# Attention: copies of the stacked operands in two halves of 512 tokens, with semaphores of their own

### What does this kernel compute?

```python
scores = jnp.einsum('bhsl,bhtl->bhst', q_lat, c) / sqrt(L)   # layer 0
scores = jnp.where(mask, scores, -jnp.inf)
w = jax.nn.softmax(scores, axis=-1)
oh = jnp.einsum('bhst,bhtd->bhsd', w, v)
...
scores = jnp.einsum('bsnh,btnh->bnst', k, q) / math.sqrt(HEAD_SIZE)   # layer 1
attn = jax.nn.softmax(scores, axis=2)
out = jnp.einsum('bnkq,bknh->bqnh', attn, v)
```

### What was edited?

Each of the 12 copies of a stack becomes two, of 512 tokens each, and each half has a semaphore. For an item the SP queue issues the 12 copies of the first half when `score2` of the item two before it has passed step (1, 3), the eighth of its twelve, and the 12 of the second half when it has passed step (1, 7), the last. TensorE waits for the first half ahead of unit 0 of `score1` and for the second ahead of unit 8, the first unit that reads tokens from 512 on. The wait for the split parts stays ahead of both halves.

```diff
-            def stack(i, p):
-                sp.wait_ge(s_split, i * 6 + 6)
+            def stack(i, p, c):
+                cols = slice(c * QC, (c + 1) * QC)
                 for r, (x, y) in enumerate(((qh, kh), (qh, kl), (ql, kh))):
-                    for part, to in ((x, qs[p]), (y, ks[p])):
+                    for of, to in ((x, qs[p]), (y, ks[p])):
                         for a in range(HP):
-                            src = part[64 * p + HD * a:64 * p + HD * a + HD, :].bitcast(F32)
-                            sp.dma_start(to[HD * r:HD * r + HD, a, :].bitcast(F32), src).then_inc(s_st[p], 16)
+                            src = of[64 * p + HD * a:64 * p + HD * a + HD, cols].bitcast(F32)
+                            sp.dma_start(to[HD * r:HD * r + HD, a, cols].bitcast(F32), src).then_inc(s_st[p][c], 16)
...
-            stack(0, 0)
-            stack(0, 1)
+            sp.wait_ge(s_split, 6)
+            for p in range(2):
+                for c in range(NH):
+                    stack(0, p, c)
             for i in range(1, NI):
+                sp.wait_ge(s_split, i * 6 + 6)
                 for p in range(2):
-                    sp.wait_ge(s_s2, item_base(i, p, N_S2) - N_S2)
-                    stack(i, p)
+                    for c in range(NH):
+                        sp.wait_ge(s_s2, item_base(i - 1, p, N_S2) + HP * STEPS.index((1, 4 * c + 3)) + HP)
+                        stack(i, p, c)
...
+            def stacked(n, u):
+
+                for c in range(NH):
+                    if u == (0, len(S1_UNITS[0]))[c]:
+                        pe.wait_ge(s_st[n % 2][c], n // 2 * (16 * DMAS) + 16 * DMAS)
+
...
-                            if nxt is not None and AHEAD[h] and not AHEAD[h - 1] and s == 2 * h and a == 0:
-                                pe.wait_ge(s_st[nxt[1]], nxt[0] * (16 * DMAS) + 16 * DMAS)
                             if ahead:
+                                stacked(*ahead[0])
                                 score1(*ahead.pop(0))
                     for m, u in ahead:
+                        stacked(m, u)
                         score1(m, u)
```

More of the change, by code:

```diff
@@ L787, in attention @@
     PS1, PS2, POD = (psum[0], psum[1], psum[7], psum[6]), psum[2:5], psum[5]
-    s_st = [sem(f"{name}_stack{p}") for p in range(2)]
+    s_st = [[sem(f"{name}_stack{p}_{c}") for c in range(NH)] for p in range(2)]
     s_res, s_inv, s_div, s_ohi, s_olo = ld.s_res, ld.s_inv, ld.s_div, ld.s_ohi, ld.s_olo
@@ L834, in _ @@
             for p in range(2):
-                sp.wait_ge(s_st[p], NI * 16 * DMAS)
+                for c in range(NH):
+                    sp.wait_ge(s_st[p][c], NI * 16 * DMAS)
             ld.load(sp)
@@ L891, in body @@
                     for q in range(2):
-                        pool.wait_ge(s_st[q], i * (16 * DMAS) + 16 * DMAS)
+                        for c in range(NH):
+                            pool.wait_ge(s_st[q][c], i * (16 * DMAS) + 16 * DMAS)
                     high(i + 1)
@@ L998, in _ @@
             pe.wait_ge(s_init, 6)
-            pe.wait_ge(s_st[0], 16 * DMAS)
             for u in range(N_AHEAD):
+                stacked(0, u)
                 score1(0, u)
```

### What does the profiler show before the change?

How to read it: one execution, slowest core, us unless ns; L and a number is a source line. 1 busy time by engine, 2 the same in 40 slices (tenths; PEclk the granted TensorE clock), 3 DMA queues, 4 the chain that set the end, 5 groups by cost and what they waited for, 6 DMA issues and landing times. The chain is left out here.

```text
span 2114.6 us, 26141 instructions
## 1 busy us (share of the span) xinstructions
PE 1881.0 (89%) x8776; PEld 1326.9 (63%) x8776; DVE 1152.7 (55%) x2599; ACT 797.6 (38%) x1524; POOL 480.6 (23%) x624
## 2 busy tenths in 40 slices
PE   6987999999866999669979999998869999999996
PEld 4564555554645777437855555554648888888885
DVE  5556666666675454365336666664754444444443
ACT  2243566666062555232005666665052111211110
POOL 0002234432502333100002344332501111111110
PEclk8987999999986999889988999999989999999998
DMA  7103344343562666771012434334230000000002
GB/s 281 60 1 90 77 98 108 89 108 81 180 244 79 206 213 206 295 275 42 1 38 60 111 84 108 89 87 138 116 140 0 30 31 30 30 0 30 30 1 80
DMA packets 72622, 209.75 MB, mean 99 GB/s; under 512 B 19121, under 2 KB 19761, under 8 KB 67633
## 3 DMA queue, kind: packets, MB, share of 16 engines
q1 hardware_dynamic: 66256, 187.71, 29.0%
q0 software_dynamic: 6240, 20.45, 2.9%
HBM read 113.48 MB, written 35.65 MB: 71 GB/s over the span
## 5 line engine op out<-in xcount | busy, mean ns | idle before, releaser
L1040 ACT ACTIVATE at_pt<-bank 128x512 f32<-128x512 f32 (+3 forms) x768 | 328.0, 497 | 241.6 <-PE bank L969 241.3
L1076 DVE CUSTOM_DVE_ANT_0 bank<-bank,neg_row 128x128 f32<-128x128 f32 (+3 forms) x512 | 245.0, 510 | 216.4 <-PE bank L934 214.9
L934 PE MATMUL bank<-at_ks,at_qs 96*128 96x512 f32 (+3 forms) x768 | 248.9, 369 | 56.9 <-DMA at_ks<-at_kh 55.5
L959 PE MATMUL bank<-at_pt,at_ve 128*64 128x512 f32 (+3 forms) x1536 | 290.9, 500 | 0.7
L969 PE MATMUL bank<-at_qs,at_ks 128*128 128x512 f32 (+3 forms) x768 | 273.9, 389 | 16.8 <-ACT at_pt L1040 14.2
L969 PEld LDWEIGHTS bank<-at_qs,at_ks 128*128 128x128 f32 x768 | 141.7, 191 | 151.0 <-issue 68.6
L869 POOL TENSOR_SCALAR_AFFINE_SELECT at_pt<-at_pt 128x256 f32<-128x256 f32 x256 | 106.0, 414 | 468.2 <-ACT at_pt L1040 466.5
L1902 PE MATMUL bank<-h_l1b_hi,ffn_whi 128*128 128x512 f32 x512 | 200.0, 391 | 9.8 <-DVE h_l1b_lo L2030 9.8
L934 PEld LDWEIGHTS bank<-at_ks,at_qs 96*128 96x128 f32 x768 | 148.6, 198 | 89.7 <-issue 32.6
L1902 PE MATMUL bank<-h_l1b_hi,ffn_wlo 128*128 128x512 f32 x512 | 199.7, 390 | 0.0
L1902 PE MATMUL bank<-h_l1b_lo,ffn_whi 128*128 128x512 f32 x512 | 199.7, 390 | 0.0
(11 more groups left out here) (315 smaller groups left out, 3311.0 us busy)
## 6 DMA issues: line engine op xcount, KB each, us to landing
moe_wo<-in_L_ffn_wo SPq DMA_DIRECT2D x39, 512.0 KB, 4.2
at_qs<-at_qh SPq DMA_DIRECT2D x128, 128.0 KB, 2.3
at_ks<-at_kh SPq DMA_DIRECT2D x128, 128.0 KB, 2.4
wmod<-in_L_wmod SPq DMA_DIRECT2D x12, 1024.0 KB, 11.1
at_ks<-at_kl SPq DMA_DIRECT2D x64, 128.0 KB, 2.4
at_qs<-at_ql SPq DMA_DIRECT2D x64, 128.0 KB, 2.4
k_l<-inverse SPq DMA_DIRECT2D x64, 128.0 KB, 2.8
moe_wi<-in_L_ffn_wi SPq DMA_DIRECT2D x8, 1024.0 KB, 8.0
```

Source lines behind the costliest of these rows:

```text
L934: nc.tensor.matmul(bank(n, u)[:, 0:cols], qs[n % 2][0:3 * HD, a, q * P:(q + 1) * P], ks[n % 2][0:3 * HD, a, c * QC:c * QC + cols], start=T ...
L959: mm = nc.tensor.matmul(POD[64 * a:64 * a + 64, at:QC], ve[p][:, tb, a, :], pt[s % PTS][:, a, at:QC], start=(tb == 0), stop=(tb == 4 * c + 3))
L1040: nc.scalar.activation(pt[s % PTS][:, a, at:QC], PS2[u % 3][:, at:QC], ACT.Exp).then_inc(s_exp, 1)
L1076: nc.vector.tensor_tensor_reduce(out=here, in0=here, in1=t.neg_row[:, QC - n:QC], scale=-1.0, scalar=3e38, op0=ALU.add, op1=ALU.min, accum ...
```

### What were the times without the change?

| | |
|---|---|
| time, median of 3 | 2116.27 us (2113.18 to 2117.72) |
| the profiled execution | 2116.3 us, span 2114.6 us, granted clock 0.943 |
| PE busy | 1881.0 us (89%) |
| DVE busy | 1152.7 us (55%) |
| ACT busy | 797.6 us (38%) |
| POOL busy | 480.6 us (23%) |
| PE in the attention of layer 0 (170 to 528 us) | 335.63 of 358 us |
| PE in the attention of layer 1 (1105 to 1450 us) | 322.16 of 345 us |
| idle before `score1` (L934), until a copy of the stack landed | 55.5 us in 30 waits |

### What was expected?

TensorE was taken to pace the attention, and SP-queue issue, about 0.63 us a copy, to pace a stack. From 2116 us, +42 for new waits, +6 for openings and -12 for p = 1 stacks gave 2152 us, range 2134 to 2172.

### Did it help?

Change in run time: +2.9%.

The kernel became slower: 2177.81 us (median of 4, 2173.96 to 2181.84) against 2116.99 us for the kernel before on the same chip, a ratio of 1.0288 (95% interval 1.0262 to 1.0315). That is 61 us. The profiled execution has a span of 2174.6 us against 2114.6 us, 60.0 us more.

The account below looks back on a forecast made before the run.

Parts of the forecast that it names:

- Issue time does not shrink with the copy: SP queue: issue takes about 0.63 us a copy whatever its size, so 24 halves take twice the time of 12 copies.
- the one way that the prediction gave for a faster kernel: SP queue: halves cost 0.32 us each, the second lands at the old time, waits go; about 2096 us, chance of faster 0.08.
- The split holds back the even items' first half: Stacks for p = 0: split at 332.44, so first half starts no earlier; second lands at 350.7, wanted at 347.18.
- The sum of the waits: TensorE's waits for stacks in both layers: 2116 + 42 + 6 - 12 = 2152 us.
- +42 us of new waits: Stacks for p = 0: new TensorE wait of 3.5 us in 14 items, 49 us, of which 42 counted.
- +6 us at the two openings: Start of each layer: second half lands 7.6 us behind the first; some 3 us twice, 6 us.
- -12 us for the odd items: Stacks for p = 1: first half starts early, both halves land in time; 14 stacks save 0.86 us each, 12 us.
- the discount from 49 to 42: New waits of p = 0 stacks: 49 us counted as 42, as the other engines' small waits shrink.
- a wait costs only its own length: TensorE in the attention: each new wait for a p = 0 stack was counted as its 3.5 us of idle.

Follow-up runs that it names:

- the kernel in which this came about in 13 of 32 places: The kernel before, with GpSimd making the low parts of the keys right behind those of the queries and nothing else changed: 2127.88 us, ratio 1.0043.

### Why was the prediction right in its direction and too small?

The change made the kernel 61 us slower (2177.81 against 2116.99 us). The prediction had said 36 us slower, 2152 us, with 2172 us as the upper bound. In what follows a stack is the set of copies that fills the operands of one item, the items with `p` = 0 are the even ones and those with `p` = 1 the odd ones, and the split is GpSimd's making of the high and low parts that the copies read.

**The main cause.** The SP queue takes about 0.6 us for each copy whatever its size, so a stack in halves takes 15.5 us of issue instead of 8.4. For the even items neither half can start before GpSimd has made the last low part of the keys, which comes as late as the end of the item two before. The second half then lands 2.7 to 4.2 us after TensorE wants it, 47.5 us in 14 items, and behind 12 of these waits TensorE's clock is lower for a while: its busy time rises by 22.2 us, of which 18.4 go when the waits are filled with matmuls. With halves for the odd items alone the kernel took 2105.36 us, 11 us less than the 2116.05 us of the kernel before beside it; with the split 3 to 4 us earlier and all copies kept, it took 2118.03 us.

**Issue time does not shrink with the copy: right.** Two copies of 128 KB took 1.14 to 1.23 us before, two of 64 KB 1.14 to 1.23 us after. This also refutes the one way that the prediction gave for a faster kernel, copies of half the size that are issued in 0.32 us each.

**The split holds back the even items' first half: right.** The prediction had the first half of an even stack start no earlier than the whole stack did, and so the second half land 3.5 us late. After the change the SP queue stood idle for 51.6 us ahead of seven stacks of layer 0 until that last part was made, and the new wait was 3.4 us in the mean.

**The sum of the waits: right in total, partly by luck, as terms were off both ways.** The prediction had +42 us of new waits, +6 us at the two openings and -12 us for the odd items, 36 us net. TensorE's idle time before the score matmuls rose by 36.2 us (55.5 to 91.7). But the new waits were 47.5 us; the discount from 49 to 42, for small waits of other engines that would shrink, had no row behind it and was not there. The openings were 10.4 us: TensorE was through its first eight units of scores in 2.9 us, and the second half landed 8.7 and 7.5 us behind the first. Against that, nearly all the old waits went, 20.9 us and not 12, and the first wait of each layer was 0.4 us shorter. The prediction had left the even items' old waits as they were. But their first half no longer waits for the end of `score2`, which in the kernel before came some 0.4 us behind the split (332.89 against 332.44 us), and its smaller copies land some 0.3 us sooner (1.5 us after the last issue instead of 1.8).

**The step that failed: a wait costs only its own length.** The sum held idle time alone and took every matmul at its speed of before. But TensorE's busy time rose as well, from 1881.0 to 1903.2 us for the same matmuls, and that 22.2 us is what the prediction lacks. Behind 12 of the 14 new waits the granted clock was 0.50 to 0.69 over 5.5 us, all or in part at 1.2 GHz, and eight matmuls of 512 columns took 3.68 instead of 1.94 us; behind 26 of the 28 waits inside the layers of the kernel before (0.27 to 1.87 us) it had stayed at 1.00. With 12 repeated matmuls put into each new wait, and all copies and waits kept, the kernel took 2156.78 us, 21 us less, and TensorE's busy time without them was 1884.8 us. The 2156.78 us are within 5 us of the predicted 2152 us: the prediction was that of a kernel whose clock stays up.

The Trainium skill's page "TensorE: Matmul & The Clock Gate", section "HAM oscillation — how this bites in real kernels", tells of a kernel in which each wait for a transfer lets the clock fall, so that every next tile starts cold. By that rule each of the 14 waits here is paid again after its end. The traces agree for 12 of them, where the eight matmuls behind one took 3.68 us, and 1.94 us when the engine had been kept busy; behind the waits of 3.34 and 2.70 us the clock stayed at 1.00.

The trace of the kernel before could have warned. Its openings began with 16.7 and 15.3 us of idle, and the clock was 0.50 in the 5.5 us behind each; behind two of its short waits, of 1.18 and 1.87 us, it was 0.69. The forecast turned waits of 0.9 us into waits of 3.5 us and put nothing behind them.

### What carries over to other kernels?

Cutting copies in two to get the first part earlier pays only where that part can start earlier: look for the last of all its conditions, here the split by another engine, before counting on the one that the edit relaxes. If the queue is paced by the number of copies, the second part comes later than the whole did, and its reader waits. And a new wait of several microseconds on TensorE has two prices, its length and the slow matmuls behind it; add the second (here 1.3 to 1.6 us for 3.4 us of idle in the mean over the 14 waits), or fill the wait.

### What did the runs show of the hardware?

A SBUF-to-SBUF copy of 32 rows occupies the SP queue some 0.6 us (two in a row 1.14 to 1.23 us), at 128 KB and at 64 KB, and so does one of a single row of 4 KB (0.59 us); the next starts 0.63 us after the start of the one before. Now and then a pair takes 1.3 to 2.7 us; after the change some 23 of 383 pairs did.

The length of an idle time alone does not say what TensorE's granted clock will be behind it. Over the 5.5 us behind waits of 3.01 to 4.20 us it was 0.50 to 0.69 twelve times, but 1.00 behind one of 3.34 and one of 2.70 us. In the kernel before, 0.69 stood behind waits of 1.18 and 1.87 us, and 1.00 behind others of 1.86, 1.59 and 1.39 us.

Two VectorE operations on 8 columns that took 0.18 and 0.17 us took 1.12 and 1.20 us beside GpSimd subtractions of 512 columns, and the kernel in which this came about in 13 of 32 places was 12 us slower than the kernel before. The Trainium skill's page "SBUF — State Buffer", section "SBUF: two separate sides", says that VectorE and GpSimd share one pair of ports: a GpSimd operation, or a VectorE operation in a two-port performance mode or with two inputs in SBUF, holds it for the whole instruction, whichever starts first, and the other is blocked. The trace agrees in its times: each of the two small operations lasts about as long as one of the two subtractions (1.26 us). The second has two inputs in SBUF; in which mode the first, a cast, ran is not shown.
